# A decoder layer with pruned attention: products on ones at the start, one product for the first head's queries and keys, and a new order of the start

**Trace summary.** The page is one execution under the profiler, slowest core; times in us unless marked ns, Lnnn a source line. Parts: engine busy times, 40 slices in busy tenths (PEclk is TensorE's granted clock), DMA queues, the critical chain, the costliest instruction groups (busy, mean ns, idle before and its releaser), DMA issues. The chain is left out here.

```text
span 600.7 us, 11008 instructions
## 1 busy us (share of the span) xinstructions
PE 555.5 (92%) x3320; PEld 371.4 (62%) x3320; DVE 454.6 (76%) x1630; ACT 356.5 (59%) x916; POOL 254.2 (42%) x371
## 2 busy tenths in 40 slices
PE   2999759999999999999999999999888999999995
PEld 0565446556666666666666656666565787777764
DVE  4599979999769999859999856456557738577553
ACT  1365557778887887888888878787671031310201
POOL 2337557565364344373343365656661210201102
PEclk9999979999999999999999999999998999999999
DMA  8200000000000000000000000000000000000000
GB/s 292 98 0 2 1 1 2 2 1 1 2 1 2 1 2 2 1 1 2 2 1 2 2 1 2 1 2 1 1 2 0 1 2 18 1 1 17 1 19 17
DMA packets 4474, 7.58 MB, mean 13 GB/s; under 512 B 649, under 2 KB 3241, under 8 KB 4162
## 3 DMA queue, kind: packets, MB, share of 16 engines
q1 hardware_dynamic: 4418, 6.90, 3.4%
HBM read 5.85 MB, written 1.05 MB: 11 GB/s over the span
## 5 line engine op out<-in xcount | busy, mean ns | idle before, releaser
L671 ACT ACTIVATE prob<-neg,low 128x384 f32<-128x384 f32 (+3 forms) x256 | 141.4, 558 | 20.9 <-DVE low L1298 20.9
L1256 DVE MATCH_REPLACE8 work<-best,work 128x131 f32<-128x131 f32 (+1 forms) x208 | 97.6, 482 | 0.0
L884 PE MATMUL bank<-ident,prob 128*128 128x128 f32 x640 | 86.8, 275 | 10.0 <-DVE low L1298 6.2
L1248 DVE MAX8 best<-work 128x8 f32<-128x131 f32 (+1 forms) x208 | 89.1, 487 | 4.9 <-POOL work L417 4.6
L884 PEld LDWEIGHTS bank<-ident,prob 128*128 128x128 f32 x640 | 74.4, 141 | 24.5 <-DVE low L1298 6.6
L676 ACT COPY probT<-bank 128x512 f32<-128x512 f32 x160 | 87.2, 588 | 1.2 <-PE bank L884 1.2
L431 POOL CAST qkh<-qk 128x512 fp32r<-128x512 f32 x64 | 39.4, 615 | 113.6 <-ACT qk L631 113.6
L400 POOL TENSOR_TENSOR qkl<-qk,qkh 128x512 fp32r<-128x512 f32 x64 | 82.3, 1286 | 11.6 <-POOLq L370 10.5
L863 PE MATMUL bank<-probT,VP 128*64 128x128 f32 (+3 forms) x512 | 76.0, 439 | 0.0
L1298 DVE CUSTOM_DVE_ANT_0 neg<-bank,room 128x512 f32<-128x512 f32 (+3 forms) x128 | 55.9, 484 | 24.8 <-PE bank L851 24.8
L1298 DVE CUSTOM_DVE_ANT_0 neg<-bank,bias 128x512 f32<-128x512 f32 (+3 forms) x128 | 55.7, 484 | 13.7 <-PE bank L851 9.7
(11 more groups left out here) (213 smaller groups left out, 1122.7 us busy)
## 6 DMA issues: line engine op xcount, KB each, us to landing
w<-in_w SPq DMA_DIRECT2D x1, 2048.0 KB
x<-in_x SPq DMA_DIRECT2D x4, 256.0 KB, 6.2
w_in<-in_w_in SPq DMA_DIRECT2D x1, 1024.0 KB, 6.1
out<-bias SPq DMA_DIRECT2D x3, 256.0 KB, 2.3
w_proj<-in_w_proj SPq DMA_DIRECT2D x1, 512.0 KB
w_in<-in_w_v SPq DMA_DIRECT2D x1, 512.0 KB
w<-in_w SPq DMA_DIRECT2D x1, 256.0 KB
out<-bias SPq DMA_DIRECT2D x4, 64.0 KB, 1.6
```

The lines of the kernel that those rows point to most:

```text
L671: activation(tile(prob[h], t), tile(neg[h], t), ACT.Exp, scale=-1.0, bias=low[h][:, t:t + 1], accum_out=total[:, t, h:h + 1]).then_inc(exp ...
L884: ins = nc.tensor.transpose(to[:, first + (t - k) * P:first + (t - k + 1) * P], prob[h][:, QOFF[t] + k * P:QOFF[t] + (k + 1) * P], ident[: ...
L1248: v.max(best[:, t, :], row).then_inc(pick_own[t], 1)
L1256: v.match_replace(row, best[:, t, :], row, MARK).then_inc(pick_own[t], 1)
```

**Starting point.**

| what | before |
|---|---|
| time, median of 3 runs | 599.3 us (596.84 to 600.01) |
| the profiled execution | 602.44 us, span 600.7 us |
| TensorE (PE) busy | 555.5 us, 92% of the span |
| VectorE (DVE) busy | 454.6 us, 76% |
| ScalarE (ACT) busy | 356.5 us, 59% |
| GpSimd (POOL) busy | 254.2 us, 42% |

**Computes.**

```python
qkv = layernorm(x) @ W_attn.T + b_attn
att = einsum('bhqd,bhkd->bhqk', q, k) / 8          # causal
S = maximum(att[:, 0], 0.0)                        # first head; key 0 and the diagonal set to 0
FF = cumsum(roll(S, 1, rows), axis=rows)           # sums of the rows ahead
att = att - FF[:, None]
keep = the min(101, i + 1) keys of smallest FF in row i, and the diagonal
y = softmax(where(keep, att, -inf)) @ v
x = x + y @ W_proj.T + b_proj
```

**Modification.** TensorE multiplies ones by ones (20 times ahead of the first transposes, 2 and 3 times between later steps), into a bank that is not read. The weights are laid out so that a head's 64 query columns and 64 key columns lie side by side; the first head's queries and keys come from one product of 128 columns, and the keys of batch 0 are evicted by VectorE while ScalarE evicts the queries. On VectorE only the first batch is normalised ahead of the pruning; the second batch's normalisation stands behind the first round of the pruning, and those of the third and fourth batch go to GpSimd, as do their powers behind the masks of the first two tiles. The eight copies of the value biases (`bv_wide`) go from VectorE to ScalarE. TensorE takes the second batch's transposes after the first batch's forward sums, and the products with these copies after the second batch's scores, into another bank.

```diff
@@ -76,7 +76,8 @@
         sb("w_in_qk", [P, 2 * D])
         kept = [sb("kept0", [P, 2, 2, 2, P], F32R)]
         w_v = w_in[:, 2 * D:3 * D]
-        b_in = sb("b_in", [P, 3 * PAIRS])
+        b_in = sb("b_in", [P, 3 * PAIRS + 1])
+        bk_first = b_in[HD:P, 3 * PAIRS:3 * PAIRS + 1]
         bq_neg = sb("bq_neg", [P, PAIRS])
         w_proj = sb("w_proj", [P, PAIRS, C])
         xwq = sb("xwq", [C, C])
...
@@ -369,12 +373,22 @@
                 pool.wait_ge(pool_own, 1)
                 pool.sem_inc(pool_own, -1)
 
-            def power(b, eps):
+            def power_of(b, eps):
 
                 pool.wait_ge(var_ready, 1)
                 pool.sem_inc(var_ready, -1)
                 own(nc.gpsimd.tensor_scalar(rstd[:, b, :], mv[:, b, :, 1], eps, None, ALU.add))
-                nc.gpsimd.tensor_tensor(rstd[:, b, :], rstd[:, b, :], halfpow[:, :], ALU.pow).then_inc(rstd_ready, 1)
+                return nc.gpsimd.tensor_tensor(rstd[:, b, :], rstd[:, b, :], halfpow[:, :], ALU.pow)
+
+            def power(b, eps):
+
+                power_of(b, eps).then_inc(rstd_ready, 1)
+
+            def normal_rows(b):
+                for t in range(NT):
+                    last = nc.gpsimd.tensor_scalar(xn0[:, b * NT + t, :], x[:, b * NT + t, :], mv[:, b, t, 0:1],
+                                                   rstd[:, b, t:t + 1], ALU.subtract, ALU.mult)
+                last.then_inc(rows_ready, 1)
 
             def head0_mask(b):
 
...
@@ -387,8 +401,8 @@
                                                 channel_multiplier=1))
                     nc.gpsimd.memset(S0[b % 2][:, QOFF[t]:QOFF[t] + 1], 0.0).then_inc(s0_ready, 1)
 
-            def ff_mask(b):
-                for t in range(NT):
+            def ff_mask(b, tiles_=range(NT)):
+                for t in tiles_:
                     pool.wait_ge(ff_read, 1)
                     pool.sem_inc(ff_read, -1)
                     d = F_all[:, b * CAUSAL + QOFF[t] + t * P:b * CAUSAL + QOFF[t] + W[t]]
...
@@ -400,9 +414,10 @@
                 return nc.gpsimd.tensor_tensor(low_, full, high.bitcast(F32), ALU.subtract)
 
             def fill_weights(pair):
-                pair_w = w_in[:, 0:2 * D].rearrange("p (k d) -> p k d", k=2)[:, :, pair * P:(pair + 1) * P]
-                own(nc.gpsimd.tensor_copy(W_HIGH[pair], pair_w))
-                split_low(W_LOW[pair], pair_w, W_HIGH[pair]).then_inc(w_ready, 1)
+                pair_w = w_in[:, pair * 2 * P:(pair + 1) * 2 * P].rearrange("p (h k d) -> p k h d", h=2, k=2)
+                high, low_ = (w.rearrange("p k (h d) -> p k h d", h=2) for w in (W_HIGH[pair], W_LOW[pair]))
+                own(nc.gpsimd.tensor_copy(high, pair_w))
+                split_low(low_, pair_w, high).then_inc(w_ready, 1)
 
             def add_ff(b, t):
 
...
@@ -444,14 +459,12 @@
 
             nc.gpsimd.memset(halfpow[:, :], -0.5)
             own(nc.gpsimd.memset(ones[:, :], 1.0))
+            pool.sem_inc(ones_ready, 1)
             own(nc.gpsimd.affine_select(out=ident[:, :], in_=ones[:, :], compare_op=ALU.is_equal, fill=0.0, base=0,
                                         pattern=[[-1, P]], channel_multiplier=1))
             own(nc.gpsimd.affine_select(out=before[:, :], in_=ones[:, :], compare_op=ALU.is_gt, fill=0.0, base=0,
                                         pattern=[[1, P]], channel_multiplier=-1))
             pool.sem_inc(const_pe, 1)
-            power(0, LN_EPS)
-            for b in range(1, B):
-                power(b, LN_EPS)
             own(nc.gpsimd.memset(drop[:, :], BIG))
             nc.gpsimd.affine_select(out=drop[:, :], in_=drop[:, :], compare_op=ALU.not_equal, fill=0.0, base=0,
                                     pattern=[[-1, P]], channel_multiplier=1)
...
@@ -459,8 +472,15 @@
                 last = nc.gpsimd.memset(rank[:, :, e:e + 1], float(E - e))
             own(last)
             pool.sem_inc(const_dve, 1)
+            power(0, LN_EPS)
             head0_mask(0)
-            ff_mask(0)
+            ff_mask(0, range(0, 2))
+            power(1, LN_EPS)
+            for b in range(2, B):
+                own(power_of(b, LN_EPS))
+            ff_mask(0, range(2, NT))
+            for b in range(2, B):
+                normal_rows(b)
 
             head0_mask(1)
             pool.wait_ge(load_rest, REST)
...
@@ -486,7 +506,6 @@
             own(nc.gpsimd.affine_select(out=sel16[:, :, :], in_=sel16[:, :, :], compare_op=ALU.is_equal, fill=0.0,
                                         base=0, pattern=[[-1, E], [0, P]], channel_multiplier=1))
             pool.wait_ge(wide_done, 1)
-            pool.sem_inc(wide_done, -1)
 
             def add_bias(b):
                 nc.gpsimd.tensor_tensor(x[:, b * NT:(b + 1) * NT, :], x[:, b * NT:(b + 1) * NT, :],
...
@@ -597,13 +616,12 @@
 
             def head0(b):
 
-                act.wait_ge(h0_mm, 1)
-                act.sem_inc(h0_mm, -1)
-                activation(q0T[b % 2][:, :], bank[6][0:HD, :], ACT.Identity, scale=-0.125, bias=bq_neg[0:HD, 0:1])
-                act.wait_ge(h0_mm, 1)
-                act.sem_inc(h0_mm, -1)
-                activation(k0T[b % 2][:, :], bank[7][0:HD, :], ACT.Identity, bias=b_in[0:HD, PAIRS:PAIRS + 1])\
-                    .then_inc(h0_ready, 1)
+                act.wait_ge(h0_mm, b + 1)
+                last = activation(q0T[b % 2][:, :], bank[6][0:HD, :], ACT.Identity, scale=-0.125,
+                                  bias=bq_neg[0:HD, 0:1])
+                if b:
+                    last = activation(k0T[b % 2][:, :], bank[6][HD:P, :], ACT.Identity, bias=bk_first)
+                last.then_inc(h0_ready, 1)
 
             def relu(b):
                 for t in range(NT):
...
@@ -634,21 +652,26 @@
             activation(bq_neg[:, :], b_in[:, 0:PAIRS], ACT.Copy, scale=-0.125).then_inc(act_own, 1)
             act.wait_ge(act_own, 1)
             act.sem_inc(act_own, -1)
+            act.wait_ge(ones_ready, 1)
+            for c in range(PAIRS):
+                last = activation(bv_wide[:, c, :], ones[:, :], ACT.Copy,
+                                  scale=b_in[:, 2 * PAIRS + c:2 * PAIRS + c + 1])
+            last.then_inc(wide_ready, 1)
             turned(0)
             head0(0)
             relu(0)
+            ff_out(0)
             turned(1)
-            ff_out(0)
             head0(1)
 
             activation(kblk[:, :, :], ones[:, :].unsqueeze(1).to_broadcast([P, B, P]), ACT.Copy, scale=0.0)
             activation(vblk[:, :, :], ones[:, :].unsqueeze(1).to_broadcast([P, B, P]), ACT.Copy, scale=0.0)
+            turned(2)
+            relu(1)
             act.wait_ge(wide_mm, 1)
             act.sem_inc(wide_mm, -1)
             for i in range(4):
-                copy(wide[:, i, :], bank[6][:, tok(i)]).then_inc(wide_read if i else wide_done, 1)
-            turned(2)
-            relu(1)
+                copy(wide[:, i, :], bank[5][:, tok(i)]).then_inc(wide_read if i else wide_done, 1)
             head0(2)
             round_x(0)
             act.wait_ge(load_rest, REST)
...
@@ -793,14 +816,12 @@
                 last.then_inc(done, 1)
 
             def turned(b):
-                transposes(lambda t: xn0[:, b * NT + t, :], bank[7], xn_ready, xnT_mm)
+                transposes(lambda t: xn0[:, b * NT + t, :], bank[7], rows_ready if b > 1 else xn_ready, xnT_mm)
 
             def head0(b):
                 pe.wait_ge(xnT_read, 1)
                 pe.sem_inc(xnT_read, -1)
-                mm(bank[6][0:HD, :], w_in[:, 0:HD], xnT_all[:, b * T:(b + 1) * T], start=True, stop=True)\
-                    .then_inc(h0_mm, 1)
-                mm(bank[7][0:HD, :], w_in[:, D:D + HD], xnT_all[:, b * T:(b + 1) * T], start=True, stop=True)\
+                mm(bank[6][:, :], w_in[:, 0:P], xnT_all[:, b * T:(b + 1) * T], start=True, stop=True)\
                     .then_inc(h0_mm, 1)
 
             def head0_scores(b):
...
@@ -935,34 +956,45 @@
                     last = nc.tensor.transpose(bank[6][:, tok(t)], attT[:, tok(t)], ident[:, :])
                 last.then_inc(attT_mm, 1)
 
+            def keep_warm(n):
+
+                for _ in range(n):
+                    mm(bank[1][:, 0:P], ones[:, :], ones[:, :], start=True, stop=True)
+
+            pe.wait_ge(ones_ready, 1)
+            keep_warm(20)
             pe.wait_ge(const_pe, 1)
             pe.sem_inc(const_pe, -1)
+            turned(0)
+            keep_warm(2)
             pe.wait_ge(load_w, 16 * len(LOAD_W))
-            turned(0)
             head0(0)
+            keep_warm(3)
             pe.wait_ge(h0_ready, 1)
             pe.sem_inc(h0_ready, -1)
+            pe.wait_ge(k0_ready, 1)
             head0_scores(0)
+            ff(0)
             turned(1)
-            ff(0)
             head0(1)
+            turned(2)
             pe.wait_ge(h0_ready, 1)
             pe.sem_inc(h0_ready, -1)
+            head0_scores(1)
 
             pe.wait_ge(load_rest, REST)
             pe.wait_ge(wide_ready, 1)
             pe.sem_inc(wide_ready, -1)
```

(48 more changed lines are left out.)

**Forecast.** Everything up to the first head's pruning was taken as one chain, with the main loop shifting whole. Savings of 2.6, 2.2 and some 1.4 us made 6.2, less 1.11: 5.1 us net, so 594.2 us, range 591.5 to 598.5.

**Effect.** Change in run time: +0.53%.

| | before | after |
|---|---|---|
| median | 601.39 us (22 runs, 596.84 to 602.63) | 604.43 us (22 runs: 21 from 600.2 to 607.14, and one of 1329.8, which the ratio leaves out) |
| ratio to before | | 1.0053, 95% interval 1.0037 to 1.0070 |
| profiled execution | 602.44 us, span 600.7 us | 600.5 us, span 598.8 us |
| VectorE's wait after the pruning | 3.73 us | 8.34 us |

A forecast was written before the change was run, and what follows sets the result against it.

The forecast's parts named there:

- The sum for the first batch: Start up to the first head's pruning: 2.6, 2.2 and some 1.4 us saved, 6.2 us earlier; 5.1 us net.
- 1.11 us of normalisation: Inside VectorE's pruning: the second batch's normalisation, four tiles, now stands there and adds 1.11 us.
- the expected 2.0: First queries-keys product to first score: one product, evicted by two engines, takes 2.0 us for 4.60, 2.6 us less.
- The step that failed: Wait after pruning: GpSimd's chain comes forward too, as other batches lose a product of about 1.0 us and start earlier.
- the strongest way to be wrong: After pruning: GpSimd's chain stays, the wait lengthens, the second batch adds a microsecond: 600.5 us; no chance of its own.
- the gain of 2.2 us: First batch's scores: products on ones keep TensorE at the later pace, 2.42 us for 4.61, 2.2 us less.

**Why the prediction was wrong.**

I had forecast 594.2 us, 5.1 us faster than the 599.3 then known of the kernel before; measured were 604.43 us against 601.39, slower by 0.53%.

- **The main cause.** The change gives the third and fourth batch's normalisation to GpSimd. GpSimd starts it only at 24.50 us, behind other work of its own, and needs 0.78 us a tile where VectorE needs 0.28; with the rows made by VectorE the third batch's began at 21.71 us. So 2.8 us of the lateness are the later start and 2.0 us the slower tiles (4 x 0.50). TensorE gets the third batch's rows only at 27.78 us and stands idle for 3.56 us. Its granted clock falls to half in that idle time (0.50 from 27 us on) and stays there until 37 us in one execution and 43 us in another, though TensorE works without a pause from 27.78 us (27.64 us in the other) on. The second batch's scores then take 4.63 us in place of 2.42. With 13 unread products of ones put into that wait, and nothing else changed, the clock held at 1.00 and the kernel took 598.0 us, 0.9976 of before in place of 1.0053. With the rows from VectorE the wait was gone too, at 597.18 us and 0.9967.
- **Why the late rows stopped TensorE.** The second batch's scores did not need the third batch's rows, and ScalarE had their queries and keys ready at 25.64 us; TensorE's program has the third batch's transposes ahead of them. The kernel before had that order as well, but there the products with the copies of the value biases filled the place ahead of these transposes (30.97 to 34.20 us), and the change moved them behind the scores. No run changed this order, so what it would save is not shown.
- **What each part costs.** From the second batch's product to its forward sums the changed kernel took 16.54 and 18.11 us in its two executions, 12.10 with the wait filled and 9.49 with the rows on time; before it was 11.07. By these single executions the wait is worth 2.6 us (12.10 - 9.49) and the clock 4.4 to 6.0 us, 7.0 to 8.6 in all. In the first pair of executions the second batch's product had come 4.81 us earlier, and the path behind it would have been 1.58 us shorter (11.07 - 9.49): 6.4 us of gain, all used up. In the second pair the product came only 2.36 us earlier (22.98 against 25.34), and the forward sums 4.69 us later (41.09 against 36.40). From these sums to the start of GpSimd's bias sum, for which VectorE waits, lie 41.4 to 42.8 us in all eight profiled executions, so that what the sums lose the main loop loses, as long as VectorE is there first.
- **The sum for the first batch was right.** I expected the pruning's start 6.2 us earlier and 1.11 us of normalisation inside it, 5.1 us net. From the product to the scores it took 2.03 us for the expected 2.0, and the scores 2.42 for 2.42; the pruning started 6.74 us earlier, the normalisation took 1.13 us, and VectorE's first biased scores came at 73.08 us in place of 78.04, 4.96 us earlier.
- **The step that failed** is the sentence that GpSimd's chain would come forward as well, because the other batches lose a product and start earlier. The other batches did lose a product, and the second did start 4.81 us earlier, but its way to the forward sums grew from 11.07 to 16.54 us. VectorE's next step needs a bias sum from GpSimd at the end of the other batches' chain. That sum came at 81.09 us where it had been at 81.44, so the 5 us turned into a wait of 8.34 us in place of 3.73; in a second execution of each kernel it came at 83.58 us where it had been at 78.33. I had listed this as the strongest way to be wrong, at 600.5 us, but had not seen the clock in it: I counted TensorE's full rate as a gain of the products on ones and didn't ask where the new order would leave TensorE idle again.
- **The clock as a gain.** The products on ones did what I expected of them at the first scores, 2.42 us in place of 4.61. But a second execution of the kernel before had these scores at 2.52 us without them, and its main loop at 79.36 in place of 82.47; the gain of 2.2 us is there in some executions only. Without the products on ones the rest of the change took 606.36 us, 1.0115 of before (interval 1.0069 to 1.0161, which just meets that of the whole change); so they are not what made it slower, and they seem to help.
- **What the order is worth** when both faults are mended: with the rows from VectorE and TensorE's waits filled, VectorE no longer waits after the pruning, and the kernel took 596.68 us, 0.9938 of before. That is 0.62%, 3.7 us of the 5.1 forecast.
- **Clock and late rows, beside the Trainium skill.** The Trainium skill's page "TensorE: Matmul & The Clock Gate", Part 1, says that the array's clock is halved when TensorE idles and that the place where it changes varies from run to run. The traces agree: the clock fell in the idle time, and came back at 37 us in one execution and at 43 us in another of the same kernel. The Trainium skill's page "GPSIMD Engine Reference", section 4.1, puts elementwise work on VectorE, with GpSimd about two times slower for operations with two inputs and roughly at line rate for those with one. The normalisation reads one tile, with two numbers per row, and took 0.78 us against 0.28, 2.8 times, so here the measurement decides.

What stays open: the loss is read in two profiled executions of each kernel, and one pair of them, 599.44 and 604.53 us, shows it whole in the start (main loop at 79.36 and 84.61). Where the other executions differ from these no trace shows; the changed kernel's go from 600.2 us at a mean clock of 0.984 to 607.14 at 0.972, and of the one of 1329.8 us no trace was kept. What another order of TensorE's program would have saved was not tried either.

**What to carry to other kernels.**

When work is moved to come earlier, follow every chain that meets it at the next common wait: the earlier one buys only the distance to the later one. Where a reordering hands inputs to a slower engine, look for the idle time that this leaves on TensorE and for work behind the wait that doesn't need it, and price the products behind it at half clock; filling such a wait with unread products is a quick test of whether the clock or the late input costs the time.

**What was not expected of the hardware.**

- After an idle time of 3.56 us the lower clock outlasted nine microseconds of unbroken work in one execution of the changed kernel and fifteen in another (PE busy without a pause from 27.78 us with the clock at 0.50 until 37 us, and from 27.64 us until 43 us). At the main loop's start it was shorter: there, after 5.47 us of idle time, PE's transposes of 1.97 us at 84.94 us were followed by the same transposes in 1.03 us at 89.23.
- The PEclk column shows 1.00 for the first 20 us of the kernel before, where the scores took 4.61 us, just as long as at half clock later. At the start of a trace the duration of a known product tells more than that column.
- GpSimd's normalisation of a 128x128 tile, with two operands by row, took 0.78 us, and its mask on a tile of the same size 0.29 us.
